# Softplus as one ScalarE function in a selective-scan kernel, with the front end reordered

## What was changed

ScalarE makes dt by its function Softplus straight from the PSUM banks of the projection, so the passes Abs, Exp and Ln of ScalarE and the last pass of VectorE go. Softplus is in another table set than the exponential of the decays; the exponential's set is loaded again behind each pair, and for the first pair softplus's set is loaded by name. In the front end TensorE embeds the fourth group ahead of the third group's transposes and waits there for the second copy of the normalised tokens; ScalarE copies the third group behind the first unit's decays; VectorE makes the third group's scaled sum behind dt * u instead of ahead of dt, and the statistics of the fourth group in the side work of unit 0.

```diff
@@ -305,7 +305,6 @@
         z_projected = sem("z_projected")
         z_ready = sem("z_ready")
         dt_projected = sem("dt_projected")
-        dt_soft = sem("dt_soft")
         dt_ready = sem("dt_ready")
         dtu_ready = sem("dtu_ready")
         b_loaded = [sem(f"b_loaded{i}") for i in range(B_RING)]
@@ -856,8 +855,9 @@
             transpose_group(1, bank[2:4])
             project_dt(0, 0)
             pe.wait_ge(u_convolved, MI)
+            pe.wait_ge(norm_copied, 2)
+            embed(3, range(GRP))
             transpose_group(2, bank[4:6])
-            embed(3, range(GRP))
             pe.wait_ge(banks01_used, 2)
             lora_first()
             project_dt(0, 1)
@@ -1239,22 +1239,11 @@
                 act.wait_ge(low_copied, c + 1)
                 act.dma_start(bc_dram[slot_of(c), :, :], low[RANK:LOW, :]).then_inc(bc_stored, 16)
 
-            def soft_exp(c, pair):
-
-                s = 3 * (PAIRS * c + pair)
+            def soft_plus(c, pair):
+
                 dst = dt_s[slot_of(c)][:, 2 * pair:2 * pair + 2, :]
                 act.wait_ge(dt_projected, PAIRS * c + pair + 1)
-                act.activation(dst, psum[:, 6:8, :], ACT.Abs).then_inc(dt_soft, 1)
-                act.wait_ge(dt_soft, s + 1)
-                act.sem_inc(wait_carrier, 1)
-                act.activation(dst, dst, ACT.Exp, scale=-1.0).then_inc(dt_soft, 1)
-
-            def soft_log(c, pair):
-                s = 3 * (PAIRS * c + pair)
-                dst = dt_s[slot_of(c)][:, 2 * pair:2 * pair + 2, :]
-                act.wait_ge(dt_soft, s + 2)
-                act.sem_inc(wait_carrier, 1)
-                act.activation(dst, dst, ACT.Ln, bias=1.0).then_inc(dt_soft, 1)
+                act.activation(dst, psum[:, 6:8, :], ACT.Softplus).then_inc(dt_ready, 1)
 
             def copy_gated(c, m, src):
                 act.wait_ge(gt_transposed, MI * c + m + 1)
@@ -1305,15 +1294,14 @@
             copy_low(0)
             copy_group(1, 2)
             rstd_by_log(2)
-            soft_exp(0, 0)
-            soft_log(0, 0)
-            copy_group(2, 4)
+            act.preload_act_table_set("softplus")
+            soft_plus(0, 0)
             copy_last_group()
+            exp_tables()
             act.wait_ge(mamba_loaded, 16 * MAMBA_LOADS)
             act.wait_ge(a_ready, 1)
             act.wait_ge(dt_ready, 1)
             act.wait_ge(banks23_used, 2)
-            act.wait_ge(norm_copied, GROUPS - 1)
 
             def early_deviation(r):
                 act.wait_ge(tail_stats, 8 * (r + 1))
@@ -1357,13 +1345,15 @@
 
                 if c == 0:
                     if i == 0:
+                        copy_group(2, 4)
+                        act.wait_ge(norm_copied, GROUPS - 1)
                         act.wait_ge(lora_done, 1)
                         act.copy(lora1[:, :], bank[0][0:LRANK, 0:DM]).then_inc(lora_copied, 1)
                     if i == 1:
                         act.wait_ge(lora_done, 2)
                         act.copy(lora2[:, :], bank[1][0:UDIM, 0:DM]).then_inc(lora_copied, 1)
-                        soft_exp(0, 1)
-                        soft_log(0, 1)
+                        soft_plus(0, 1)
+                        exp_tables()
                     if i == 3:
                         rstd_by_log(3)
                         flip_mean(3, 3)
@@ -1407,13 +1397,11 @@
                         silu_z(x_, 1, SIDE_A)
                         exp_tables()
                     if i == 23:
-                        soft_exp(x_, 0)
-                    if i == 24:
-                        soft_log(x_, 0)
+                        soft_plus(x_, 0)
+                        exp_tables()
                     if i == 27:
-                        soft_exp(x_, 1)
-                    if i == 28:
-                        soft_log(x_, 1)
+                        soft_plus(x_, 1)
+                        exp_tables()
                     if i == 31:
                         silu_z(x_, 2, SIDE_A)
                         silu_z(x_, 3, SIDE_B)
@@ -1648,12 +1636,6 @@
             mean_var(2)
             make_norm(2)
             find_coefs(2)
-            add_norm(2, banks01_used)
-            def finish_dt(c, pair):
-                dve.wait_ge(dt_soft, 3 * (PAIRS * c + pair + 1))
-                dt = dt_s[slot_of(c)][:, 2 * pair:2 * pair + 2, :]
-                dve.scalar_tensor_tensor(out=dt, in0=psum[:, 6:8, :], scalar=0.0, in1=dt, op0=ALU.max,
-                                         op1=ALU.add).then_inc(dt_ready, 1)
 
             def scan(c, i, m2):
                 n, q, pair = unit(c, i), i % NST, i // NST
@@ -1692,15 +1674,13 @@
                 r = tiles_of(chunk_start(c) // P + 2 * half, 2)
                 dve.tensor_tensor(r, r, src[:, :], ALU.add).then_inc(resid_added, 1)
 
-            finish_dt(0, 0)
             dve.wait_ge(dt_ready, 1)
             dve.wait_ge(u_ready, 2)
             for m in range(2):
                 dve.tensor_tensor(dtu_s[0][:, m, :], dt_s[0][:, m, :], u_s[0][:, m, :], ALU.mult).then_inc(dtu_half, 1)
             dve.wait_ge(dtu_half, 2)
             dve.sem_inc(dtu_ready, 1)
-            tile_stats(3, range(GRP))
-            mean_var(3)
+            add_norm(2, banks01_used)
 
             def early_stats(r):
                 kind, g_ = ROUNDS[r]
@@ -1726,8 +1706,9 @@
             def side(c, i):
 
                 if c == 0:
-                    if i == 1:
-                        finish_dt(0, 1)
+                    if i == 0:
+                        tile_stats(3, range(GRP))
+                        mean_var(3)
                     if i == 1:
                         dve.wait_ge(lora_done, 3)
                         dve.tensor_tensor(lin_w[:, :, :], lin_w[:, :, :], bank[0].rearrange("p (k n) -> p k n", k=KD),
@@ -1737,11 +1718,6 @@
                         add_out(c - 1, 0, SIDE_A)
                     if i == 6:
                         add_out(c - 1, 1, SIDE_B)
-                if c + 1 < NCH:
-                    if i == 23:
-                        finish_dt(c + 1, 0)
-                    if i == 27:
-                        finish_dt(c + 1, 1)
                 if c == NCH - 2:
                     if i in (28, 29):
                         early_stats(i - 28)
```

## The program it belongs to

```python
def _mamba(x, in_w, conv_w, conv_b, xproj_w, dt_w, dt_b, A_log, D, out_w):
    u, z = jnp.split(jnp.einsum('bld,ed->ble', x, in_w), 2, axis=-1)
    ...                                        # u: causal convolution of 4 taps, then silu
    x_dbl = jnp.einsum('bld,ed->ble', u, xproj_w)
    dt = jax.nn.softplus(jnp.einsum('blr,dr->bld', x_dbl[..., :DT_RANK], dt_w) + dt_b)
    Bm = x_dbl[..., DT_RANK:DT_RANK + D_STATE]
    Cm = x_dbl[..., DT_RANK + D_STATE:]
    dA = jnp.exp(dt[..., None] * -jnp.exp(A_log))
    dBu = dt[..., None] * Bm[:, :, None, :] * u[..., None]
    # h = dA_t * h + dBu_t along the tokens; y = sum over states of h * C_t
    ...
    y = (y + u * D) * jax.nn.silu(z)
    return jnp.einsum('bld,ed->ble', y, out_w)
```

## The kernel as it stood

| | before |
|---|---|
| time, median of 3 runs | 1172.45 us (1172.11 to 1172.73) |
| the profiled execution's own time | 1170.29 us |
| its span | 1168.5 us |
| TensorE busy (matmuls) | 985.6 us, 84% |
| VectorE busy | 975.4 us, 83% |
| GpSimd busy | 897.1 us, 77% |
| ScalarE busy | 656.7 us, 56% |
| ScalarE table loads, line 1232 | 33, 42.3 us |
| mean granted TensorE clock | 0.892 |

### One profiled run, no edit

How to read it: one execution, slowest core, us unless ns; L and a number is a source line. 1 busy time by engine, 2 the same in 40 slices (tenths; PEclk the granted TensorE clock), 3 DMA queues, 4 the chain that set the end, 5 groups by cost and what they waited for, 6 DMA issues and landing times.

```text
span 1168.5 us, 13241 instructions
## 1 busy us (share of the span) xinstructions
PE 985.6 (84%) x4436; PEld 664.0 (57%) x4436; DVE 975.4 (83%) x1095; ACT 656.7 (56%) x1111; POOL 897.1 (77%) x419
## 2 busy tenths in 40 slices
PE   7979858986997699779977997799675788989998
PEld 5455546554755565556556646655465566666654
DVE  4878999899889998998999899989999988534131
ACT  3776764566467546665665466558665752323332
POOL 4599899999969998998899989988999866310000
PEclk8789989987897799789968997898788899999999
DMA  9235444444434444354444443544474421000011
GB/s 266 97 114 171 135 161 150 162 156 157 148 103 172 161 154 146 126 162 144 147 160 154 162 150 131 166 155 135 157 249 148 135 72 44 1 0 1 1 37 36
DMA packets 86032, 149.83 MB, mean 128 GB/s; under 512 B 12017, under 2 KB 17991, under 8 KB 85673
## 3 DMA queue, kind: packets, MB, share of 16 engines
q1 hardware_dynamic: 85132, 148.38, 38.6%
q10 hardware_dynamic: 832, 0.60, 0.2%
HBM read 146.33 MB, written 2.62 MB: 127 GB/s over the span
## 4 chain that ended last, share of the span: by engine, by line
PE 52%; DVE 25%; issue 10%; ACT 9%; POOL 2%; DMA 1%; DVEq 0%; POOLq 0%; SPq 0%; ACTq 0%
PE psum L728 16%; DVE psum L1672 13%; PE psum L797 11%; PE psum L1106 5%; DVE state L1679 5%; PE psum L773 4%; DVE state L1672 4%; PE psum L1037 3%; PE psum L1013 3%; ACT psum L1280 2%; PE psum L736 2%; PE psum L757 2%; PE psum L830 2%; POOL state L603 1%; PE psum L786 1%
## 5 line engine op out<-in xcount | busy, mean ns | idle before, releaser
L584 POOL TENSOR_TENSOR state<-dtu,b_bc 128x1024 f32<-128x1024 f32 x255 | 594.4, 2359 | 9.3 <-PE psum L797 9.1
L797 PE MATMUL psum<-ident,state 128*128 128x128 f32 x2048 | 314.0, 312 | 150.9 <-DVE state L1679 133.2
L1280 ACT ACTIVATE psum<-dt,a_neg 128x512 f32<-128x512 f32 x512 | 332.5, 682 | 156.5 <-DVE state L1679 117.1
L797 PEld LDWEIGHTS psum<-ident,state 128*128 128x128 f32 x2048 | 276.2, 162 | 244.1 <-DVE state L1679 132.1
L603 POOL TENSOR_TENSOR state<-state,c_bc 128x1024 f32<-128x1024 f32 x88 | 207.4, 2357 | 51.4 <-issue 22.7
L1672 DVE TENSOR_TENSOR_SCAN psum<-psum,carry,state 128x512 f32<-128x512 f32 x168 | 206.0, 1272 | 9.3 <-ACT psum L1280 9.3
L1672 DVE TENSOR_TENSOR_SCAN psum<-psum,state 128x512 f32<-128x512 f32 x168 | 195.8, 1211 | 19.9 <-ACT psum L1280 17.6
L1679 DVE TENSOR_TENSOR state<-psum,c_bc 128x1024 f32<-128x1024 f32 x168 | 205.6, 1224 | 5.3
L728 PE MATMUL psum<-normT,fold_w 128*128 128x512 f32 x448 | 201.4, 592 | 0.0
L728 PEld LDWEIGHTS psum<-normT,fold_w 128*128 128x128 f32 x448 | 80.6, 190 | 81.1 <-issue 81.1
L1672 DVE TENSOR_TENSOR_SCAN state<-psum,carry,state 128x512 f32<-128x512 f32 x88 | 107.8, 1267 | 1.5 <-ACT psum L1280 1.5
(11 more groups left out here) (154 smaller groups left out, 1105.4 us busy)
## 6 DMA issues: line engine op xcount, KB each, us to landing
b_bc<-bc_scratch SPq DMA_DIRECT2D x256, 256.0 KB, 3.6
c_bc<-bc_scratch SPq DMA_DIRECT2D x256, 256.0 KB, 3.6
w<-in_w SPq DMA_DIRECT2D x2, 1024.0 KB, 7.3
out<-resid SPq DMA_DIRECT2D x8, 256.0 KB, 2.1
conv_bc<-in_f_conv_w SPq DMA_DIRECT2D x1, 1024.0 KB, 9.4
conv_bc<-in_b_conv_w SPq DMA_DIRECT2D x1, 1024.0 KB, 9.2
proj_w<-in_proj_w SPq DMA_DIRECT2D x1, 654.5 KB, 5.2
ids<-in_ids SPq DMA_DIRECT2D x2, 256.0 KB, 5.7
```

Source lines behind the costliest of these rows:

```text
L584: pool.tensor_tensor(state[:, n % RING, :, :], dtu_s[slot_of(c)][:, 2 * pair:2 * pair + 2, :], b_bc[:, r, :].unsqueeze(1).to_broadcast([P, ...
L797: mm = pe.matmul(y_block(t, m2), state[:, n % RING, m2, t * P:(t + 1) * P], ident[:, :], is_transpose=True, start=(opens and t % 2 == 0 an ...
L1280: act.activation(banks[:, m2, :], dt_s[slot_of(c)][:, m, :], ACT.Exp, scale=a_neg[:, d, q, m:m + 1]).then_inc(decay_ready, 1)
```

## A guess before measuring

VectorE was taken as the limit in each chunk's second half, with GpSimd close behind. 15.8 us from 14 pairs + 1.2 us at the front - 4 us = 13 us gained: 1159.5 us, between 1153 and 1169 us.

## Measured

New time over old: 0.9948, so faster.

| | before | after |
|---|---|---|
| time, median of 5 runs | 1172.11 us (1171.97 to 1172.73) | 1165.85 us (1163.61 to 1167.81) |
| the profiled execution's own time | 1170.29 us | 1166.54 us |
| its span | 1168.5 us | 1164.7 us |
| VectorE busy | 975.4 us | 957.7 us |
| ScalarE busy | 656.7 us | 667.6 us |

The ratio is 0.9948, with a 95% interval of 0.9937 to 0.9959: 6.3 us faster, inside the range given and less than half of the 13 us forecast. VectorE lost 17.7 us of work, close to the 16 x 1.13 = 18.1 us priced; the time fell by about a third of that. Line 1232 loads the exponential's tables again; the loads of softplus's own set come on top, 15 at line 1246 and one at line 1297, 1.28 us each.

The account below looks back on a forecast made before the run.

Parts of the forecast that it names:

- GpSimd's lead over VectorE: End of chunk 1: GpSimd's products for unit 30 are done 2.7 us before the scan that reads them, hardly able to start earlier.
- A gain of 2.26 us: Second half of a chunk with two dt pairs: VectorE's gain there, said to eat nearly all of GpSimd's 2.7 us lead.
- the 4 us taken off: Deduction of about a quarter from the gain, for GpSimd's small lead and first-half projections that run at TensorE's pace.
- the front's 1.2 us: Front: first pair's path shrinks from 4.3 to 2.3 us, third group's copy and fourth's sums come later; 1.2 us gained.
- The lump "just fits": ScalarE, second halves: 3.6 us of loads and softplus in one lump; next decays ready at 252.4 us, VectorE wants them at 252.8.
- VectorE's saving of 1.13 us a pair: Second halves, where VectorE is the limit: removing a pair's finish brings the next scan 1.13 us earlier.
- the 15.8 us: Second halves of all chunks but the last: 14 dt pairs at 1.13 us each give 15.8 us.
- Softplus's cost: ScalarE, each pair: one pass about as long as the 1.004 us pass, plus two table loads of 1.28 us each.
- the dear softplus: Softplus pass takes 3.1 us, VectorE waits 1.7 us a pair, time about 1180 us; slower by over 0.2% had chance 0.06.
- TensorE's pace in the first halves: First halves of chunks: the projections go at TensorE's pace, not VectorE's; part of the reason for taking off about a quarter.

## Looking back

### Why the prediction was wrong

**Main cause.** The change can take 15 us off the time (the difference of the medians with two moves made in both kernels, below), but in the chunks that open a pass (0, 2, 4, 6; 8 of the 14 pairs in the scan) GpSimd was not ready to let VectorE run ahead. There VectorE's freed time turned into waits for GpSimd's products: 9.8 us in the second halves of those chunks, against none before. With the carry (a unit's last state, copied aside by ScalarE) of unit 16 copied ahead of ScalarE's silu passes and softplus moved behind the carries of units 22 and 26, the kernel took 1156.2 us, 9.6 us less than after; the same two moves in the kernel before gave 1171.2 us, no change. The second halves of the opening chunks add up to 223.4 us before, 226.8 us after and 215.2 us after with the moves; 9.0 us off the 223.4 us had been forecast.

**The step that failed.** The prediction took GpSimd's lead over VectorE from one row, the end of chunk 1 (2.7 us at unit 30), used it for all chunks, and took 4 us off the gain for it. That chunk is of the kind that continues a pass. The opening chunks had less lead already in the kernel before. These are the product and the scan of unit 30 in its chunk 2:

```profile
383.90 4.69 POOL L584 TENSOR_TENSOR state<-dtu,b_bc 128x1024 f32<-128x1024 f32 x2
```

```profile
387.04 2.34 DVE L1672 TENSOR_TENSOR_SCAN psum<-psum,state 128x512 f32<-128x512 f32 x2
```

The first of the two products is done at 386.28 us, 0.8 us before the scan; in chunks 0 and 4 the lead was 0.3 and 0.4 us, in chunks 3 and 5 it was 2.3 us. At unit 28, the first behind both finishes, it was 1.5 to 2.0 us in all four opening chunks and 3.3 to 3.6 us in chunks 1, 3 and 5. A gain of 2.26 us fits into the one kind and not into the other. Where the lead was there, the forecast came near: the second halves of chunks 1, 3 and 5 fell by 1.9, 2.4 and 0.9 us. In an opening chunk ScalarE also copies each unit's last state before GpSimd may overwrite it. Two chains of about the same length, both through such a copy, hold GpSimd there. One is a stand-still of 5.0 us in unit 17, for a copy behind two silu passes, with at most 0.6 us of a gap in GpSimd's work after it; the kernel before has it too. The other is the lump of load, softplus and load ahead of the copy for unit 22, and 14 us of GpSimd's work from there to the product that VectorE wants for unit 28. So the 4 us taken off should have been at least 9 us, 8 pairs at 1.13 us; the sum would then have given 8 us, and 6.8 us without the front's 1.2 us, against 6.3 us measured. That is near, but not the whole account: the opening halves did not stay but rose by 3.4 us, the first halves of chunks 1 to 6 fell by 1.7 us, and the next point had no term.

**What the sum left out: the chunk's end.** The next chunk's first scan waits for decays which stand in ScalarE's order behind the z projection of TensorE. Over chunks 0 to 6 VectorE waited 1.5 us there before and 6.6 us after (with both moves still 5.2 us). So some 5 us of what VectorE saves is given back there, in chunk 5 1.2 us. No run cut this wait, so what it costs by itself is not shown.

**The lump "just fits": right for VectorE in chunk 1, wrong for GpSimd.** The prediction checked ScalarE's 3.6 us against the decays that VectorE wants next, in chunk 1. That held: the lump there cost VectorE nothing. In each opening chunk it cost VectorE 0.5 us at unit 24, and 1.8 us at unit 2 of chunk 0, where softplus of the second pair stands at the front. It did not ask who else waits for ScalarE. In chunk 2 the copy for GpSimd came 5.0 us after the decays of unit 23 had begun, and GpSimd waited 0.6 us for it. With Abs in softplus's place and without the table loads (so that dt has another value), the kernel took 1165.0 us, and with the copy of unit 16 moved and nothing else 1167.4 us, both as after; with both 1153.3 us. Either chain alone holds the gain back.

**VectorE's saving of 1.13 us a pair: right where VectorE sets the pace.** The halves of chunks 1 and 3 gave 1.9 and 2.4 us for 2.26 us. With both moves in both kernels the seven second halves differ by 11.0 us of the 15.8 us; VectorE still waits for ScalarE's lump there (0.45 us for each pair in chunk 2) and at the ends of chunks 3 and 5 (1.3 and 1.2 us). The whole change is then worth 15.0 us, front included.

**Softplus's cost: right.** The pass took 1.025 us and each load 1.28 us, so the dear softplus that would have ended at 1180 us did not come.

**The front, 1.2 us: not settled.** The first scan came 3.2 us earlier (49.4 against 52.5 us), but the third unit's scan only 0.9 us and that of unit 15 only 0.2 us, and chunk 1 began 1.7 us later than before (171.3 against 169.6 us), all in one profiled execution of each kernel. With the front end's order of before and softplus kept, the kernel took 1168.9 us against 1165.9 us; both scatter by more than that.

**TensorE's pace in the first halves.** Their lengths go with the granted clock and not with the change alone. In chunk 1 the first half took 55.9 us at a mean granted clock of 0.97 before and 57.7 us at 0.91 after; in chunk 2 it was 58.9 us at 0.88 and 56.7 us at 0.94. Over chunks 1 to 6 the sum fell by 1.7 us. This spreads single executions over some us. In the opening chunks' second halves, where the gain is missing, the mean clock was the same in chunks 2 and 4 (0.82 in both kernels); it was lower after in chunk 0 (0.85 against 0.88), whose half rose most, and higher in chunk 6 (0.82 against 0.79).

### What to carry to other kernels

Work freed on the engine that sets the pace is only worth what the next engine's lead allows, and that lead has to be read in every kind of stage, not in one sample; here the trace of before already had both, 2.3 to 2.7 us in one kind of chunk and 0.3 to 0.8 us in three chunks of the other. When passes of an engine are gathered into one lump, ask of every instruction queued behind the lump who waits for it; here a copy of 0.2 us held up an engine that had 14 us of work to do before the next deadline. When two cuts do nothing alone, try them together before giving up either: two chains of about equal length hid each other here.

### What the runs showed of the hardware

Softplus costs about what Abs costs: 1.025 us for 128x1024 elements out of PSUM, against 1.004 us. A table load took 1283 ns on average in 49 loads. The Trainium skill, "ScalarE: Activation LUTs", section "What ACT_TABLE_LOAD costs", has the same 1283 ns, and adds a drain of about 1380 ns to each switch. No such time shows here: the decays end at 361.45 us, the load runs from 361.47 us, and softplus begins at 362.76 us. By the page's total of 2.66 us for each switch a lump of two switches and softplus would last some 6.3 us, an estimate; it lasts 3.6 us.

The half of chunk 5 in after gained 0.9 us and that of chunk 3 2.4 us. At the end of chunk 5 ScalarE waits for a projection of TensorE. This is the windows view around that point (each: stretch, length, busy time and count of PE, PEld, DVE, ACT and POOL, granted clock, DMA share, GB/s), then the wait in the timeline:

```profile
710.00:716.00 6.00, 1.97 (x8) 1.57 (x8) 5.97 (x6) 5.10 (x8) 6.00 (x3) 0.68 0.35 124
716.00:722.00 6.00, 5.12 (x12) 3.00 (x13) 5.59 (x6) 1.90 (x3) 6.00 (x4) 0.50 0.54 175
```

```profile
722.34 1.28 ACT L1229 ACT_TABLE_LOAD   x1 [2.12 <-PE psum L735]
```

TensorE had been busy for 2.0 of 6 us, its granted clock was 0.50 (1.2 GHz) in the next 6 us, and ScalarE waited 2.12 us for the projection; the next chunk's first scan came 1.2 us late. At the end of chunk 3 the same wait of ScalarE was 0.85 us and at the end of chunk 1 0.36 us; there the clock was 0.56 and then 1.00 in the two like stretches (270 to 276 and 276 to 282 us). These are three ends of one execution. That a part of what VectorE saves at a chunk's end depends on where TensorE's clock is low fits them, and is not shown: no run changed the clock alone.
